# Fifth pair of a two-way recurrence two slots earlier in a 60-slot schedule

## The chip, the cores and the metric

One core of a Trainium2 chip runs the whole program. The metric is the device time of the program in microseconds (us); lower is better. Engines: TensorE (PE) multiplies matrices, VectorE (DVE) does elementwise work and scans, ScalarE (ACT) does activations, GpSimd (POOL) a few small things, and SyncE (SP) issues the DMAs.

## What is computed

```
x = x + conv_attention(group_norm(x))      # 8 images, 96 channels, 64 x 64
x = x + rwkv(group_norm(x))

rwkv:  k, v, r = xs @ Wk, xs @ Wv, xs @ Wr          # xs: 4096 tokens x 96 channels
       x_bi = 0.5 * (scan(k, v) + flip(scan(flip(k), flip(v))))
       h = layer_norm(sigmoid(r) * x_bi) * ln_g + ln_b
       out = h @ Wo
```

The first line holds a 1x1 convolution, a 3x3 depthwise convolution for q, k and v, a softmax over the 24 x 24 products of the channels of a head, and a second depthwise convolution of the attended v. `scan` is a numerically stable weighted running mean over the 4096 tokens, which is done forwards and backwards.

## The kernel before

The 4096 pixels of an image are 8 chunks of 512. Image b goes through two phases, and the phases of neighbouring images run side by side in one **step**: step s does the convolutions and the attention of image s (`b0` in the code), the recurrence of image s-1 (`b1`), the last pairs of the recurrence of image s-2 (`b2`), and the first group norm of image s+1 (`bn`). Steps 1 to 7 have a convolution and a recurrence; step 8 has only the recurrence of the last image, with a table of its own (`ALONE`), and step 0 only a convolution.

A step is written out by hand in 60 **slots** (0 to 59). Every engine runs the same loop over the slots and issues in each slot what tables of numbers put there; each engine runs its own instructions strictly in that order and waits on semaphores for the others. On TensorE, slots 0 to 32 each make one 128-pixel block of q and k (21 matmuls, L612) and add it to the Gram matrix of q and k (L659, L660); slots 33 to 42 make 5 chunks of v in halves of 10 and 11 matmuls; slots 43 to 58 make the 8 output chunks of the second convolution in the same halves.

The attention between them is a latency chain, table `ATT`, one link to a slot: norms from the Gram matrix (DVE, slot 34), a matmul and the logits (PE L691, DVE L1159 to L1168, slot 35), softmax (ACT L862, DVE L1171 and L1173, slot 36), two factor products (PE L694, L695, slot 37), their scaling and spreading over the taps (DVE L1178, L1179, slot 37), the matrices (PE L699, slot 38), their largest element (DVE L1184 to L1189, PE L703, DVE L1191 to L1196, slot 39), and the split in two halves of 16 bits (ACT L868, DVE L1200, slot 40), after which SP packs the matrices with five DMAs (L476 to L479).

The recurrence takes the chunks in **pairs**: pair j is chunk j forwards and chunk 7-j backwards. Table `BESIDE` holds the slot in which each pair starts and, for each link of the pair's chain, how many slots later it comes: running maximum (`max`, DVE L1329, L1332), difference (`diff`, L1340), five activations (`exp`, ACT L951 to L957), a scan of the weights (`scan`, DVE L1287 to L1296), three products (`weigh`, L1303 to L1306), a scan of the values (`sums`, L1312), `num` (L1318), `den` (ACT L943, L945), `y` (L1270, and L1276 for j of 4 and more). The pairs 4 to 7 also finish the tokens of both directions: `r` (PE L747), `sigmoid` (ACT L936, with a table load before and after it), the gate product (`gate`, DVE L1265), centring (`centre`, PE L733), `square` (ACT L929), variance (`var`, PE L725), `rstd` (ACT L914, L916), `norm` (DVE L1260), the output matmul (`wo`, PE L713) and the sum into x (`last`, DVE L1250). Within a slot an engine issues in the order group norms, convolution and attention, recurrence of b2, recurrence of b1; and within the recurrence of one image last, norm, gate, y, scan, weigh, sums, num, max, diff on DVE, and rstd, square, sigmoid, den, exp on ACT.

k, v, r and the variance of all pairs share one pair of banks of PSUM (`PROJ`), so each of these matmuls waits until the one before it was read. The depthwise taps of 24 rows of v are done on DVE in two rounds of 8 slots (`TAP_SLOT`, L1127), two instructions to a slot. The first group norm of the next image ends with three small instructions of DVE in slot 26 (L1065 to L1069); the q and k block of slot 27 needs the bank that they read.

Of the kernel before, what the change touches and what calls it, by code (L numbers as in the profile page):

```python
# [40 lines left out]
NCH = N // CHUNK  # L41
# [31 lines left out]
PAIRS = NCH  # L73
HALF = NCH // 2
# [8 lines left out]
SLOTS = CSLOT[-1] + 2  # L83
PERIOD = SLOTS + 1
UNIT_SLOT = [6, 7, 20, 21]
TAP_SLOT = [9, 23]
TAP_PARTS = 8


BESIDE = dict(pairs=[9, 17, 24, 31, 38, 44, 51, 60], max=0, diff=1, exp=2, scan=4, weigh=5, sums=6, den=6, num=7, y=8, r=8,  # L90
              sigmoid=9, gate=10, centre=11, square=12, var=13, rstd=14, norm=15, wo=16, last=17)
ALONE = dict(pairs=[7, 13, 19, 25, 31, 37, 43, 49], max=0, diff=0, exp=2, scan=5, weigh=5, sums=8, den=6, num=8, y=9, r=5,
             sigmoid=7, gate=10, centre=10, square=11, var=12, rstd=13, norm=13, wo=14, last=16)

# [21 lines left out]

ATT = dict(norms=34, logits=35, softmax=36, factors=37, taps=37, matrices=38, largest=39, split=40)
GN2 = dict(stats=0, mean=1, spread=2, var=3, scale=4, bias=5, copied=6, r=20)  # L120
GN1 = dict(stats=20, mean=23, spread=24, var=25, scale=26)
STREAM = 2
STATS_SLOT = [3, 6, 12, 16]
LOAD_SLOT = [0, 1, 5, 8, 14, 18, 48, 51]
KEEP_SLOT = 22
SPLIT_SLOT = [45, 48, 51, 54]
# [3 lines left out]
def ring():  # L130

    items = [item for i in range(NQ) for item in
             [("q", i)] + [("g2", 0)] * (i == GN2["mean"]) + [("g1", 0)] * (i == GN1["mean"]) +
             [("v", u) for u in range(UNITS) if UNIT_SLOT[u] == i]]
    where, before_it, last = {}, {}, {}
    for item in items:
        if item[0] in ("g1", "g2"):
            bank = 2
        else:
            at = item[1] if item[0] == "q" else UNIT_SLOT[item[1]]  # L140
            busy = GN2["mean"] < at <= GN2["copied"] or GN1["mean"] < at <= GN1["scale"]
# [5 lines left out]
RING_BANK, RING_BEFORE = ring()  # L147


class Image:  # L150
# [24 lines left out]
def before(b):  # L175

    return not isinstance(b.n, int) or b.n > 0
# [8 lines left out]
def build(nc, x, params, setup_params, dw_qkv, pix_mask_in, out):  # L186
    ctx = ExitStack()
    with ctx:
# [111 lines left out]
        def lnu(b, j):  # L300
            return HALF * b + j - HALF
# [276 lines left out]
        def _(pe):  # L578
# [5 lines left out]
            def group_var(g, b):  # L584
                s, c = G[g], 2 * g
                pe.wait_ge(s["t"], b + 1)
                pe.matmul(GN_BANK[g][0:C, c + 1:c + 2], gavg, gn[g][:, 3:4], start=True, stop=True).then_inc(s["var"], 1)

            def project_kv(b, n, times):

                j, which, d = n // 4, n % 4 // 2, n % 2
                if n == 0:
                    pe.wait_ge(kvr_ready, 2 * b + 1)
                if times is ALONE:
                    if n == 0:
                        pe.wait_ge(bias_sb, b + 1)
                    if j:
                        pe.wait_ge(kv_evac, NCH * b + n // 2 - 1)
                else:
# [105 lines left out]
            def recurrence(b, slot, times, nxt=None):  # L705
                j = at(slot, times, "wo", HALF)
                if j is not None:
                    for d in range(2):
                        if d == 0 and final(times, j):
                            pe.wait_ge(hn_first, 1)  # L710
                        elif d == 1 or not final(times, j):
                            pe.wait_ge(hn_ready, lnu(b, j) + 1)
                        pe.matmul(bank[6 + d][0:C, :], woG[:], sq[:, d * CHUNK:(d + 1) * CHUNK],  # L713
                                  start=True, stop=True).then_inc(wo_done, 1)
                j = at(slot, times, "var", HALF)
                if j is not None:
                    if times is ALONE:
                        pe.wait_ge(ln_var, lnu(b, j))
                    pe.wait_ge(gate_ready, lnu(b, j) + 1)
                    for d in range(2):  # L720
                        if d == 0 and final(times, j):
                            pe.wait_ge(sq_first, 1)
                        elif d == 1 or not final(times, j):
                            pe.wait_ge(sq_ready, lnu(b, j) + 1)
                        pe.matmul(bank[4 + d][0:C, :], chan_avg, sq[:, d * CHUNK:(d + 1) * CHUNK],  # L725
                                  start=True, stop=True).then_inc(var_done, 1)
                j = at(slot, times, "centre", HALF)
                if j is not None:
                    pe.wait_ge(h_ready, lnu(b, j) + 1)
                    if j > HALF or before(b):  # L730
                        pe.wait_ge(fin, lnu(b, j))
                    for d in range(2):
                        pe.matmul(bank[6 + d][0:C, :], center, hbuf[:, d * CHUNK:(d + 1) * CHUNK],  # L733
                                  start=True, stop=True).then_inc(hc_done, 1)
                j = at(slot, times, "r", HALF)
                if j is not None:
                    if j == HALF:
                        pe.wait_ge(kvr_ready, 2 * b + 2)
                        pe.wait_ge(kv_evac, NCH * (b + 1))
                    elif times is ALONE:  # L740
                        pe.wait_ge(gate_ready, lnu(b, j))
                    else:
                        pe.wait_ge(ln_var, lnu(b, j))
                    if j == PAIRS - 1 and nxt is not None:
                        pe.wait_ge(kv_evac, NCH * nxt + 2)
                    for d in range(2):
                        pe.matmul(side(LONE_R if times is ALONE else PROJ, d), kvr_scaled[:, QK:QK + C], xslot(b, chunk_of(j, d)),  # L747
                                  start=True, stop=True).then_inc(r_proj, 1)

            def step(b0, b1, b2, bn):  # L750
                times = BESIDE if b0 is not None else ALONE
                for slot in slots_of(b0, times):
# [32 lines left out]
                    if b2 is not None:  # L785
                        recurrence(b2, slot + PERIOD, BESIDE, b1 if b0 is not None else None)
                    if b1 is not None:
                        recurrence(b1, slot, times)
# [680 lines left out]
```

## Time and profile before

| what | value |
|---|---|
| time, median of 3 runs | 1953.13 us (1946.67 to 1953.38) |
| the profiled execution: its time | 1950.03 us |
| its span, first to last instruction | 1948.1 us |
| steps 1 to 7 in it | 201.1 to 1746.1 us, seven steps of 204 to 226 us |
| PE busy | 1580.0 us (81%) |
| DVE busy | 1507.2 us (77%) |
| ACT busy | 1000.3 us (51%) |
| mean granted clock of TensorE | 0.92 of full speed |

The times lie 1.9 us above the span in the profiled execution. Where a step is walked through below it is step 4 (convolution of image 4, recurrence of image 3), which runs from 855.84 to 1079.91 us.

### The profile page before, as it was taken

Reading aid. Unit: us, or ns where it says so; the run is one execution under the profiler, and the core shown is the slowest. Engines: PE = TensorE matmul, PEld = TensorE weight load, DVE = VectorE, ACT = ScalarE, POOL = GpSimd, SP = SyncE. Lnnn points to the kernel's source line nnn. Section 1 sums busy time; section 2 is a strip of 40 time slices with the busy share of each in tenths; the row PEclk is TensorE's granted clock in tenths of the full one; section 3 lists DMA queues with packets and bytes.
Section 4 is the critical chain, followed back from the end, with each engine's and each line's share of the span. In section 5 each row is a group of like instructions: output and inputs, shape, how many; then the busy total and the mean of one; then the engine's idle time right before and its main releaser. Section 6 shows DMA issues by size and latency. Waiting matters only on the chain. (4 is left out here: it accounts for less than half of the span.)

```text
span 1948.1 us, 26400 instructions
## 1 busy us (share of the span) xinstructions
PE 1580.0 (81%) x9860; PEld 1046.1 (54%) x9860; DVE 1507.2 (77%) x2073; ACT 1000.3 (51%) x1205; POOL 38.5 (2%) x37
## 2 busy tenths in 40 slices
PE   0799988899878998888888998799888999786235
PEld 0795775467744675456743676346753677432011
DVE  5324487987889788887879778897888878898896
ACT  1222354655546554655546555555546555356465
POOL 5000000000000000000000000000000000000000
PEclk9999998999998999889998999899998999987557
DMA  3203110220212120220211111121202102100001
GB/s 83 78 26 81 52 50 23 66 60 24 60 36 72 33 74 20 59 65 17 66 39 54 56 49 34 51 62 37 66 23 58 36 6 61 31 2 20 12 0 32
DMA packets 41075, 86.47 MB, mean 44 GB/s; under 512 B 11857, under 2 KB 18801, under 8 KB 38641
## 3 DMA queue, kind: packets, MB, share of 16 engines
q1 hardware_dynamic: 40944, 84.73, 16.0%
q8 instruction: 82, 1.34, 0.3%
q14 instruction: 49, 0.39, 0.1%
HBM read 36.19 MB, written 12.58 MB: 25 GB/s over the span
## 5 line engine op out<-in xcount | busy, mean ns | idle before, releaser
L612 PE MATMUL banks<-wq_a,x_a 128*128 128x192 f16 (+1 forms) x2376 | 420.7, 248 | 49.0 <-DVE cols L1415 29.9
L612 PE MATMUL banks<-wq_b,x_b 128*128 128x192 f16 (+1 forms) x2376 | 420.2, 248 | 0.0
L856 ACT ACTIVATE qkT<-banks,pix_mask 128x192 f32<-128x192 f32 (+1 forms) x264 | 109.2, 417 | 437.8 <-PE banks L612 437.7
L612 PEld LDWEIGHTS banks<-wq_a,x_a 128*128 128x128 f16 (+1 forms) x2376 | 237.8, 100 | 80.5 <-issue 48.9
L612 PEld LDWEIGHTS banks<-wq_b,x_b 128*128 128x128 f16 (+1 forms) x2376 | 235.8, 99 | 34.3 <-issue 33.8
L612 PE MATMUL banks<-v_a,a_a 128*96 128x512 f16 x576 | 227.9, 396 | 0.0
L612 PE MATMUL banks<-v_b,a_b 128*96 128x512 f16 x576 | 225.9, 392 | 0.0
L1296 DVE TENSOR_TENSOR_SCAN q_run<-ax,q_run,bx 96x512 f32<-96x512 f32 x128 | 157.2, 1268 | 71.4 <-ACT ax L957 67.8
L733 PE MATMUL banks<-hbuf,par 96*96 96x512 f32 x128 | 84.6, 796 | 121.4 <-DVE hbuf L1265 121.4
L604 PE MATMUL banks<-xs,kvr_scaled 96*96 96x512 f32 x256 | 130.6, 637 | 48.4 <-ACT kv L846 40.9
L1127 DVE SCALAR_TENSOR_TENSOR v_acc<-xn_m,dws,v_acc 96x378 f32<-96x378 f32 (+3 forms) x256 | 139.9, 594 | 26.5 <-ACT v_acc L884 26.5
L1332 DVE TENSOR_TENSOR_SCAN o_run<-cols,o_run,kv 96x512 f32<-96x512 f32 x128 | 157.2, 1268 | 2.3
L1312 DVE TENSOR_TENSOR_SCAN p_run<-ax,p_run,bx 96x512 f32<-96x512 f32 x128 | 156.6, 1264 | 0.0
L612 PE MATMUL banks<-x_a,wq_a 128*96 128x512 f16 x360 | 146.6, 407 | 0.0
L612 PE MATMUL banks<-x_b,wq_b 128*96 128x512 f16 x360 | 145.4, 404 | 0.0
L951 ACT ACTIVATE bx<-dk,cols 96x1024 f32<-96x1024 f32 x64 | 73.5, 1148 | 131.1 <-DVE dk L1340 100.4
L659 PE MATMUL banks<-qkT 128*96 128x192 f32 x528 | 132.0, 331 | 7.0 <-ACT qkT L856 7.0
L943 ACT ACTIVATE rden<-q_run 96x1024 f32<-96x1024 f32 x64 | 67.5, 1055 | 106.7 <-DVE q_run L1304 106.7
L612 PEld LDWEIGHTS banks<-v_b,a_b 128*96 128x96 f16 x576 | 73.4, 127 | 73.5 <-issue 25.1
L612 PEld LDWEIGHTS banks<-v_a,a_a 128*96 128x96 f16 x576 | 73.6, 128 | 72.1 <-issue 22.9
L612 PE MATMUL banks<-wq_c,x_c 96*128 96x192 f16 (+1 forms) x792 | 110.2, 247 | 0.0
L733 PEld LDWEIGHTS banks<-hbuf,par 96*96 96x96 f32 x128 | 23.9, 206 | 159.0 <-DVE hbuf L1265 133.0
(179 smaller groups left out, 2798.0 us busy)
## 6 DMA issues: line engine op xcount, KB each, us to landing
xst<-x SPq DMA_DIRECT2D x56, 384.0 KB, 3.7
xs<-x SPq DMA_DIRECT2D x15, 768.0 KB, 7.2
x_b<-x_a SPq DMA_DIRECT2D x32, 195.0 KB, 2.5
x_c<-low SPq DMA_DIRECT2D x96, 65.0 KB, 2.0
out<-xs SPq DMA_DIRECT2D x8, 768.0 KB, 4.3
out<-xs SPq DMA_DIRECT2D x14, 384.0 KB, 4.0
v_b<-v_a SPq DMA_DIRECT2D x16, 195.0 KB, 2.5
v_c<-low SPq DMA_DIRECT2D x48, 65.0 KB, 2.1
```

Source lines behind the costliest of these rows:

```text
L604: pe.matmul(side(proj_of(times, which), d), kvr_scaled[:, which * C:(which + 1) * C], xslot(b, chunk_of(j, d)), start=True, stop=True).the ...
L612: mm = pe.matmul(dst, stationary, moving, start=(i == 0), stop=(i == n - 1))
L659: pe.matmul(GRAM[0:C, 0:QK], r[:, 0:C], r[:, 0:QK], start=(i == 0), stop=False)
L733: pe.matmul(bank[6 + d][0:C, :], center, hbuf[:, d * CHUNK:(d + 1) * CHUNK], start=True, stop=True).then_inc(hc_done, 1)
L856: act.activation(qkT[0:m, i % QRING, :], QBANK[RING_BANK["q", i]][0:m, 0:QK], ACT.Copy, scale=pix_mask[0:m, i:i + 1]).then_inc(qk_evac, 1)
L943: act.activation(halves(rden[:]), before_t(q_run), ACT.Ln).then_inc(ln_den, 1)
L951: act.activation(bx[:], dk[:], ACT.Relu, bias=rw, scale=-1.0)
L1127: dve.scalar_tensor_tensor(out=acc, in0=src, scalar=dws[:, t:t + 1], in1=acc, op0=ALU.mult, op1=ALU.add).then_inc(taps_done[u % 2], 1)
L1296: dve.tensor_tensor_scan(after_t(q_run, d), direction(ax, d), direction(bx, d), start(q_run, d), ALU.mult, ALU.add).then_inc(q_ready, 1)
L1312: dve.tensor_tensor_scan(after_t(p_run, d), direction(ax, d), direction(bx, d), start(p_run, d), ALU.mult, ALU.add).then_inc(p_ready, 1)
L1332: dve.tensor_tensor_scan(after_t(o_run, d), rw.to_broadcast([C, CHUNK]), kslice(b, 0, j, d), start(o_run, d), ALU.add, ALU.max).then_inc(o ...
```

## The change

The fifth pair (j = 4) starts at slot 36 in place of 38, and all its links but the gate product and the centring come two slots earlier. For the pairs 4 to 7 the gate product comes 11 slots after the start in place of 10 and the centring 12 in place of 11; so for the fifth pair these two come one slot earlier (47 and 48) and for the others one slot later. The second round of taps runs in slots 24 to 31 in place of 23 to 30, and its copies follow one slot later. The factor products of the attention stand at slot 36 in place of 37 on TensorE. Two instructions of statistics of the next image stand at slot 4 in place of 6. The waits for the shared banks are written from a table (`shared_banks`, `banks_free`) that lists the uses in the order of the slots and waits for the reader of the use before, in place of conditions written by hand.

```
-TAP_SLOT = [9, 23]
+TAP_SLOT = [9, 24]
...
-BESIDE = dict(pairs=[9, 17, 24, 31, 38, 44, 51, 60], max=0, diff=1, exp=2, scan=4, weigh=5, sums=6, den=6, num=7, y=8, r=8,
-              sigmoid=9, gate=10, centre=11, square=12, var=13, rstd=14, norm=15, wo=16, last=17)
+BESIDE = {'pairs': [9, 17, 24, 31, 36, 44, 51, 60], 'max': 0, 'diff': 1, 'exp': 2, 'scan': 4, 'weigh': 5, 'sums': 6, 'den': 6, 'num': 7, 'y': 8, 'r': 8, 'sigmoid': 9, 'gate': 11, 'centre': 12, 'square': 12, 'var': 13, 'rstd': 14, 'norm': 15, 'wo': 16, 'last': 17}
...
-ATT = dict(norms=34, logits=35, softmax=36, factors=37, taps=37, matrices=38, largest=39, split=40)
+ATT = {'norms': 34, 'logits': 35, 'softmax': 36, 'factors': 36, 'taps': 37, 'matrices': 38, 'largest': 39, 'split': 40}
...
-STATS_SLOT = [3, 6, 12, 16]
+STATS_SLOT = [3, 4, 12, 16]
...
+            def banks_free(b, use, alone=False):
+
+                mine = [u for u, _ in SHARED].index(use)
+                for k in range(1, len(SHARED)):
+                    (kind, i), lag = SHARED[mine - k]
...
+                if kind == "kv":
+                    pe.wait_ge(kv_evac, NCH * image + i + 1)
+                elif kind == "var":
+                    pe.wait_ge(ln_var, HALF * image + i - HALF + 1)
+                else:
+                    pe.wait_ge(gate_ready, HALF * image + i - HALF + 1)
...
-                    if which or j:
-                        pe.wait_ge(kv_evac, NCH * b + n // 2)
-                    if which == 0 and j < 2 and before(b):
-                        pe.wait_ge(ln_var, HALF * b - 1 + j)
+                elif d == 0:
+                    banks_free(b, ("kv", n // 2))
```

Three places of the order show what moves; the rows are those of step 6, and the other steps have the same.

The first is DVE from the softmax product (L1173, L1203 after) to the spreading over the taps and what follows it. Before:

```order
L1173 TENSOR_SCALAR bd<-logits,att 96x96
L1303 TENSOR_TENSOR bx<-bx,kv 96x1024
L1304 SCALAR_TENSOR_TENSOR q_run<-ex,q_run 96x2x512
L1306 SCALAR_TENSOR_TENSOR ex<-ex,kv 96x1024
L1178 TENSOR_SCALAR m<-banks,cols 96x96
L1179 TENSOR_TENSOR xn_m<-banks,par 96x864
L1217 SCALAR_TENSOR_TENSOR low<-banks,v_a 96x8x64
L1312 SCALAR_TENSOR_TENSOR p_run<-ax,p_run,bx 96x512 x2
L1318 TENSOR_TENSOR p_run<-ex,p_run 96x2x512
L1329 COPY o_run<-o_run 96x2
L1332 SCALAR_TENSOR_TENSOR o_run<-cols,o_run,kv 96x512 x2
```

The same place on DVE in the changed kernel:

```order
L1203 TENSOR_SCALAR bd<-logits,att 96x96
L1333 TENSOR_TENSOR bx<-bx,kv 96x1024
L1334 SCALAR_TENSOR_TENSOR q_run<-ex,q_run 96x2x512
L1336 SCALAR_TENSOR_TENSOR ex<-ex,kv 96x1024
L1359 COPY o_run<-o_run 96x2
L1362 SCALAR_TENSOR_TENSOR o_run<-cols,o_run,kv 96x512 x2
L1208 TENSOR_SCALAR m<-banks,cols 96x96
L1209 TENSOR_TENSOR xn_m<-banks,par 96x864
L1247 SCALAR_TENSOR_TENSOR low<-banks,v_a 96x8x64
L1342 SCALAR_TENSOR_TENSOR p_run<-ax,p_run,bx 96x512 x2
L1370 TENSOR_TENSOR dk<-kv,o_run 96x1024
L1348 TENSOR_TENSOR p_run<-ex,p_run 96x2x512
```

The running maximum of the fifth pair (o_run) now stands ahead of the attention's two products (m, xn_m), and its difference (dk) ahead of the largest element of the matrices, where it stood behind it.

The second is ACT from the reciprocal weights of the fourth pair (rden) on. Before:

```order
L945 ACTIVATE rden<-rden 96x1024
L898 ACTIVATE v_a<-banks 96x8x64
L868 ACTIVATE a_a<-banks,att 96x480
L868 ACTIVATE a_a<-banks,att 96x384
L951 ACTIVATE bx<-dk,cols 96x1024
L952 ACTIVATE ax<-dk,cols 96x1024
L954 ACTIVATE ex<-dk,par 96x1024
L956 ACTIVATE bx<-bx 96x1024
L957 ACTIVATE ax<-ax 96x1024
L898 ACTIVATE v_a<-banks 96x8x64 x2
```

The same place on ACT in the changed kernel:

```order
L975 ACTIVATE rden<-rden 96x1024
L981 ACTIVATE bx<-dk,cols 96x1024
L982 ACTIVATE ax<-dk,cols 96x1024
L984 ACTIVATE ex<-dk,par 96x1024
L986 ACTIVATE bx<-bx 96x1024
L987 ACTIVATE ax<-ax 96x1024
L928 ACTIVATE v_a<-banks 96x8x64
L898 ACTIVATE a_a<-banks,att 96x480
L898 ACTIVATE a_a<-banks,att 96x384
L928 ACTIVATE v_a<-banks 96x8x64
```

The five activations of the fifth pair now stand ahead of the copy of v chunk 5 (the first v_a) and of the split of the attention's matrices (a_a); they stood behind both.

The third is DVE at slots 22 to 24, on the way to the group norm of the next image. Before:

```order
L1306 SCALAR_TENSOR_TENSOR ex<-ex,kv 96x1024
L1127 SCALAR_TENSOR_TENSOR v_acc<-xn_m,dws,v_acc 96x6x63 x2
L1312 SCALAR_TENSOR_TENSOR p_run<-ax,p_run,bx 96x512 x2
L1127 SCALAR_TENSOR_TENSOR v_acc<-xn_m,dws,v_acc 96x384 x2
L1318 TENSOR_TENSOR p_run<-ex,p_run 96x2x512
```

The same place on DVE in the changed kernel:

```order
L1336 SCALAR_TENSOR_TENSOR ex<-ex,kv 96x1024
L1342 SCALAR_TENSOR_TENSOR p_run<-ax,p_run,bx 96x512 x2
L1157 SCALAR_TENSOR_TENSOR v_acc<-xn_m,dws,v_acc 96x6x63 x2
L1348 TENSOR_TENSOR p_run<-ex,p_run 96x2x512
```

One pair of tap instructions (v_acc) no longer stands ahead of the scan of the values; the round ends one slot later.

## Rows read from the trace of the kernel before

**Rows 1.** Step 4, sum of steps 1-7: length, busy PE, PEld, DVE, ACT, POOL, clock, DMA

```profile
855.84:1079.91 224.07, 196.13 (x1232) 130.63 (x1233) 182.50 (x254) 124.30 (x150) 1.78 (x3) 0.94 0.18 49
...
sum 1544.97, PE 1346.14 PEld 902.92 DVE 1260.22 ACT 842.89 POOL 11.94; mean PE 192.31 PEld 128.99 DVE 180.03 ACT 120.41 POOL 1.71
```

**Rows 2.** Waits in steps 1 to 7: who waited for whom, us, times, longest

```profile
PE banks L733 <- DVE hbuf L1265: 52.3, 12, 7.6
...
DVE low L1217 <- ACT v_a L898: 31.6, 7, 4.5
...
PE banks L703 <- DVE bd L1189: 26.3, 7, 4.5
...
PE banks L612 <- DVE gn L1069: 14.2, 6, 2.4
```

**Rows 3.** PE in step 4 in order of time: start, duration, idle before

```profile
990.51 0.41 PE L694 MATMUL banks<-bd,wkpT 96*96 96x96 f32 x2 [0.64 <-DVE bd L1173]
...
995.13 1.69 PE L699 MATMUL banks<-xn_m,m 96*96 96x480 f32 x4 [1.63 <-DVE xn_m L1179]
1003.48 0.63 PE L703 MATMUL banks<-bd,ones 96*96 96x96 f32 x2 [4.47 <-DVE bd L1189]
1022.67 1.88 PE L747 MATMUL banks<-xs,kvr_scaled 96*96 96x512 f32 x4
1037.62 3.73 PE L733 MATMUL banks<-hbuf,par 96*96 96x512 f32 x4 [6.27 <-DVE hbuf L1265]
```

**Rows 4.** DVE in step 4, in the same columns

```profile
990.19 0.27 DVE L1173 TENSOR_SCALAR bd<-logits,att 96x96 f32<-96x96 f32 x1
...
999.41 2.46 DVE L1332 TENSOR_TENSOR_SCAN o_run<-cols,o_run,kv 96x512 f32<-96x512 f32 x2
...
1006.57 1.22 DVE L1340 TENSOR_TENSOR dk<-kv,o_run 96x1024 f32<-96x1024 f32 x1
...
1013.45 0.69 DVE L1217 SCALAR_TENSOR_TENSOR low<-banks,v_a 96x512 f16<-96x512 f32 x1 [4.51 <-ACT v_a L898]
...
1036.34 1.22 DVE L1265 TENSOR_TENSOR hbuf<-hbuf,gate 96x1024 f32<-96x1024 f32 x1 [2.80 <-ACT gate L936]
...
1037.81 2.46 DVE L1296 TENSOR_TENSOR_SCAN q_run<-ax,q_run,bx 96x512 f32<-96x512 f32 x2
```

**Rows 5.** DVE at the end of step 4, in the same columns

```profile
1064.29 1.28 DVE L1250 SCALAR_TENSOR_TENSOR xs<-banks,cols,xs 96x1024 f32<-96x1024 f32 x1 [1.43 <-PE banks L713]
...
1078.40 0.75 DVE L1227 SCALAR_TENSOR_TENSOR xs<-banks,att,xs 96x512 f32<-96x512 f32 x1 [0.73 <-PE banks L612]
```

**Rows 6.** ACT in step 4, in the same columns

```profile
1004.82 1.12 ACT L868 ACTIVATE a_a<-banks,att 96x480 f16<-96x480 f32 x2 [9.41 <-DVE att L1196]
1007.82 1.15 ACT L951 ACTIVATE bx<-dk,cols 96x1024 f32<-96x1024 f32 x1 [1.87 <-DVE dk L1340]
...
1011.89 1.04 ACT L957 ACTIVATE ax<-ax 96x1024 f32<-96x1024 f32 x1
1012.84 0.58 ACT L898 ACTIVATE v_a<-banks 96x512 f16<-96x512 f32 x1
```

**Rows 7.** SP packing the attention's matrices: step 4; all steps, with KB and landing

```profile
1007.15 1.95 SPq L479 DMA_DIRECT2D a_c<-a_a  x3
...
a_c<-a_a SPq DMA_DIRECT2D x24, 18.0 KB, 1.8
```

**Rows 8.** PE at the start of step 5

```profile
1089.13 1.96 PE L733 MATMUL banks<-hbuf,par 96*96 96x512 f32 x4 [1.02 <-DVE hbuf L1265]
```

**Rows 9.** DVE and PE around the group norm of the next image, step 4

```profile
944.82 1.12 DVE L1127 SCALAR_TENSOR_TENSOR v_acc<-xn_m,dws,v_acc 96x378 f32<-96x378 f32 x2
...
958.99 0.24 PE L612 MATMUL banks<-wq_a,x_a 128*128 128x192 f16 x1 [2.39 <-DVE gn L1069]
```

**Rows 10.** Two stretches of step 4: length, PE busy, granted clock, DMA

```profile
1002.30:1009.10 6.80, 5.62 (x15) 0.50 0.08 19
1036.40:1043.20 6.80, 5.58 (x9) 0.50 0.26 69
```

More of the change, by code:

```diff
@@ L114, in final @@
     return times is ALONE and j == PAIRS - 1
-ATT = dict(norms=34, logits=35, softmax=36, factors=37, taps=37, matrices=38, largest=39, split=40)
+ATT = {'norms': 34, 'logits': 35, 'softmax': 36, 'factors': 36, 'taps': 37, 'matrices': 38, 'largest': 39, 'split': 40}
 GN2 = dict(stats=0, mean=1, spread=2, var=3, scale=4, bias=5, copied=6, r=20)
-GN1 = dict(stats=20, mean=23, spread=24, var=25, scale=26)
+GN1 = {'stats': 20, 'mean': 23, 'spread': 24, 'var': 25, 'scale': 26}
 STREAM = 2
-STATS_SLOT = [3, 6, 12, 16]
+STATS_SLOT = [3, 4, 12, 16]
 LOAD_SLOT = [0, 1, 5, 8, 14, 18, 48, 51]
@@ L147, with shared_banks @@
 RING_BANK, RING_BEFORE = ring()
+def shared_banks():
+    uses = []
+    for j, p in enumerate(BESIDE["pairs"]):
+        if j < HALF:
+            uses += [(p - 3 + w, 0, ("kv", 2 * j + w)) for w in range(2)]
+        else:
+            uses += [(p + BESIDE["var"], 1, ("var", j)), (p + BESIDE["r"], 3, ("r", j))]
+    uses.sort(key=lambda u: (u[0] % PERIOD, u[1] if u[1] == 0 or u[0] >= PERIOD else u[1] + 4))
+    return [(use, slot // PERIOD) for slot, _, use in uses]
+SHARED = shared_banks()
 class Image:
@@ L587, in group_var @@
                 pe.matmul(GN_BANK[g][0:C, c + 1:c + 2], gavg, gn[g][:, 3:4], start=True, stop=True).then_inc(s["var"], 1)
+            def banks_free(b, use, alone=False):
+                mine = [u for u, _ in SHARED].index(use)
+                for k in range(1, len(SHARED)):
+                    (kind, i), lag = SHARED[mine - k]
+                    ago = lag - SHARED[mine][1] + (1 if k > mine else 0)
+                    if not (ago > 0 and not before(b)) and not (alone and ago < 0 and kind == "kv"):
+                        break
+                else:
+                    return
+                image = b - ago
+                if kind == "kv":
+                    pe.wait_ge(kv_evac, NCH * image + i + 1)
+                elif kind == "var":
+                    pe.wait_ge(ln_var, HALF * image + i - HALF + 1)
+                else:
+                    pe.wait_ge(gate_ready, HALF * image + i - HALF + 1)
             def project_kv(b, n, times):
@@ L598, in project_kv @@
                         pe.wait_ge(kv_evac, NCH * b + n // 2 - 1)
-                else:
-                    if which or j:
-                        pe.wait_ge(kv_evac, NCH * b + n // 2)
-                    if which == 0 and j < 2 and before(b):
-                        pe.wait_ge(ln_var, HALF * b - 1 + j)
+                elif d == 0:
+                    banks_free(b, ("kv", n // 2))
                 pe.matmul(side(proj_of(times, which), d), kvr_scaled[:, which * C:(which + 1) * C], xslot(b, chunk_of(j, d)),
@@ L718, in recurrence @@
                         pe.wait_ge(ln_var, lnu(b, j))
-                    pe.wait_ge(gate_ready, lnu(b, j) + 1)
+                    else:
+                        banks_free(b, ("var", j), nxt is None)
                     for d in range(2):
@@ L741, in recurrence @@
                         pe.wait_ge(gate_ready, lnu(b, j))
[L742 to L745, printed above, removed]
+                    if times is not ALONE:
+                        banks_free(b, ("r", j), nxt is None)
                     for d in range(2):
@@ L787, in step @@
                     if b1 is not None:
-                        recurrence(b1, slot, times)
+                        recurrence(b1, slot, times, b0)
                     if bn is not None:
```

## The prediction

> **What bounds the kernel now.** I read the busy time by step first [rows 1]. Steps 1 to 7 take 1545.0 us of the span, and in them PE is busy for 1346.1 us and DVE for 1260.2 us. Neither is full: PE stands for 28 us of a step ((1545.0 - 1346.1) / 7). The list of waits in the same steps says for whom [rows 2]: for the gate product of DVE (52.3 us), for the largest element of the attention's matrices (26.3 us), and for the group norm of the next image (14.2 us in six waits). DVE for its part stands 31.6 us for copies of v by ACT.
>
> The timelines of step 4 show how these hang together. PE waits three times along the attention (0.64, 1.63 and 4.47 us) and then 6.27 us in front of the centring of pair 4 [rows 3]. DVE works back to back through this stretch but for 4.51 us in front of the low part of a v chunk, and 2.80 us in front of the gate product [rows 4]. The 4.51 us have their cause on ACT: the five activations of pair 4 run from 1007.82 to 1012.93, and the copy of v that DVE needs stands behind them [rows 6]. DVE's next work, the scan of pair 4, waits with it. So from the softmax to the end of the step DVE sets the pace, held up twice by ACT, and PE follows it.
>
> **The taps.** One pair of tap instructions leaves the work that stands ahead of the group norm of the next image. The pair takes 1.12 us, about 1.05 from its start to the next one's, and PE's block of slot 27 waits 2.39 us for that norm [rows 9]. DVE is saturated there, so the wait falls to about 1.3: **1.05 us a step, in the six steps that have a next image** [rows 2]. The pair comes back in slot 31, where a wait of DVE for the copies of the taps covers part of it; if that cover is missing, it is 1.05 us ahead of the attention's norms, which PE does not wait for now. Bounds: 0 and 1.1.
>
> **The factor products.** They stand one half chunk earlier on PE, about 2.2 us (the second factor and a half of 11 matmuls fill the time from 990.9 to the wait of 1.63 us before 995.13, 2.6 us; the half moved has 10). The softmax product that they need ends at 990.46 as before [rows 4], so PE waits some 2.8 us in place of 0.64 and does the half chunk behind it. That costs PE nothing as long as a later wait takes it up.
>
> **Pair 4 in the attention.** On DVE everything between the softmax product and the end of the first scan of pair 5 (1037.81 + 2.46 = 1040.3) is the same work in another order. So its gain is the change in DVE's idle time, now 4.51 + 2.80 = 7.3 us [rows 4]. Walked through with the durations of the rows:
> The maximum of pair 4 (2.46 and a copy, 2.6 together) now stands ahead of the products that PE's matrices wait for, so these start at 997.7 in place of 995.13. The difference (1.2) now stands ahead of the largest element, so L703 starts at 1004.7 in place of 1003.48, and the scale of the split is there at 1006.0 in place of 1004.8.
> ACT can begin the five activations when the difference of pair 4 and the numerator of pair 3 are done. Both stand ahead of the largest element, which DVE reaches at 1001.9 + 1.2 = 1003.1. They take 5.1 us, to 1008.2. The copy of v chunk 5 is queued behind them (0.6, to 1008.8), then the split (1.1, to 1009.9) [rows 6]. DVE, ready at 1006.0, stands for that copy: **2.8 us idle in place of 4.51.**
> The split and its packing: the last DMA was issued 3.2 us after the split ended (1009.1 against 1005.9) and lands 1.8 later [rows 6, 7], so the first output chunk can start at 1014.9. From there PE has six half chunks (13.8) and the r product of pair 4 (1.9), and reaches the centring of pair 4 at 1030.6.
> The r product stands two slots earlier, so the sigmoid is ready long before DVE wants it and the 2.80 us go. With 7.3 - 2.8 = 4.5 us won the gate product ends at 1033.1 in place of 1037.6, and PE waits 2.5 us for it in place of 6.27.
> What is late next is pair 5: its difference ends four instructions (3.7 us) ahead of the gate product's end, at 1029.4; ACT's five activations follow, to 1034.5, and DVE stands 1.4 us for them. Idle after: 2.8 + 1.4 = 4.2. **Gain 3.1 us a step**, in all seven. Bounds: 0 (below), and 7.3, no idle left (above).
>
> **The end of the step.** The output product of pair 4 stands two slots earlier, at 52, so that DVE's 1.43 us in front of `last`, and the 0.73 us in front of the last chunk of x [rows 5], go, since PE is no longer behind. I take 1.4 and half of 0.73: **1.8 us in the six steps with a next image.** Bounds 0 and 2.2.
>
> **The gate product one slot on.** For pair 6 it leaves slot 1 for slot 2, behind the difference of pair 7 and the two small instructions of the second group norm. PE's centring stands behind the norm's second matmul then, and its wait of 1.02 us [rows 8] goes; ACT gets pair 7 a product (1.2) earlier. I take **1.0**; bounds 0 and 1.3.
>
> **At no cost.** The waits of the shared banks name the same readers, written in another way. The statistics in slot 4 (two short instructions) come ahead of three products of pair 7, and DVE waits for PE soon after, in slots 6 to 8. The copies of the taps move by one slot and their DMAs on SP with them; they are wanted at slot 43.
>
> **The clock.** TensorE's granted clock was 0.50 of full, the lower of its two levels (1.2 of 2.4 GHz), in the 6.8 us around and after the 4.47 us wait, and again after the 6.27 us wait [rows 10]. The waits along the attention stay, and one of about 3 us appears at slot 0, where PE will wait for DVE. A stretch of half that length at half rate (3.4 us, an estimate) costs 1.7; I charge 0.6 a step, since most of it falls in time in which PE waits anyway: -3.6 in all.
>
> **Sum.** 1.05 + 3.1 + 1.8 + 1.0 = 6.95 us in six steps, 41.7; 3.1 in step 7; less 3.6: 41 us. The profiled execution took 1950.0, so 1909; the median of the runs, 1953.1, lies 3.1 above it, so **1912 us** for the median, 2.1% faster.
>
> **The rivals.**
> *ACT becomes the bound (chance 0.22).* The five activations now stand between DVE and the split, and every us by which they start or end late is idle time of DVE. For it: ACT stood 9.41 us for the scale before the split [rows 6], time that is gone now. Against: ACT is busy 124 of 224 us [rows 1]. If it takes the 3.1 us back, 3.85 a step stay: 23 us less the clock's 3.6, about 1933 us (1925 to 1943).
> *Only the taps help (0.08).* If PE's own work sets the length of the step, only what shortens a wait ahead of slot 33 counts: 1.05 x 6 = 6, 1947 us, no change that can be told. The 28 us in which PE stands in a step speak against it. That the change does nothing at all is in this case.
> *The clock stays low (0.10), slower.* Three waits of 2 to 3 us stand close together along the attention, then one for the packing. PE's work from the factors (990.5) to the first output chunk is 16.7 us at full rate (six half chunks of 2.3; 0.6, 1.7 and 0.6 of the attention, [rows 3]) and 33.4 at half, to 1023.9; that is 9.0 late, of which the wait for the gate product covers 2.5. The 6.5 left eat nearly the whole gain of 6.95, so the kernel gets slower when half rate holds for more than some 35 us a step; at 45 us it loses 5 a step, 1988 us. Against it: rows 10 show 6.8 us after a wait of 4.47, the longest so far in the attention, and the longest of the new waits is about 2.8.
> The Trainium skill, "TensorE: Matmul & The Clock Gate", Part 1, says that the throttled state is the default and that activity releases it; "Why this matters for your kernels" on the same page advises against idle gaps between bursts of matmuls. By that rule a change that adds a wait to the attention should pay for it in clock; the 0.50 after both long waits agrees with it, and by it alone the rival above would be likelier than I make it.
> *More than the sum (0.05).* The clock costs nothing and DVE loses its last idle time: 1895 to 1902.
>
> **Numbers.** The forecast has 0.55, with a range of its own of 1902 to 1924. A measurement of this kernel can tell about 0.5% (10 us) from no change. Faster by more: 0.55 + 0.22 + 0.05 = 0.82; within: 0.08; slower: 0.10. The range that leaves out 2 in 10 reaches from the better case over the forecast to the end of the first rival: 1895 to 1943.
>
> **What the changed profile would show.** PE's waits: about 1.3 in front of slot 27; 2.8, 2.0 and 2.8 along the attention; 2.5 in front of the centring of pair 4; some 3 in slot 0. DVE: 2.8 idle in front of the low part of v chunk 5, none before the gate product, 1.4 before the scan of pair 5. Step 4 takes about 217 us in place of 224. The prediction is wrong if DVE idles more than 7 us between the softmax and pair 5's scan, or if PE's clock stays at 0.50 for tens of us a step.

## The result, and the profile after

| | before | after |
|---|---|---|
| median of the runs | 1953.26 us (1946.67 to 1955.71, 4 runs) | 1896.25 us (1893.84 to 1899.13, 4 runs) |
| profiled execution, its span | 1950.03, 1948.1 us | 1893.84, 1891.9 us |
| steps 1 to 7 | 1545.0 us | 1489.3 us |
| mean granted clock | 0.920 | 0.933 |

The ratio is 0.9718, with a 95% interval of 0.9695 to 0.9742: 57 us faster, where the forecast had 41. The direction was right, and the time lies inside the range at its better end, in the region of the rival "more than the sum" (1895 to 1902) and outside the likeliest case's own range of 1902 to 1924.

The lines of the changed kernel are those of before plus 30 in the code of the slots (the mask of the gate product, L1265, is L1295; the centring, L733, is L765; the convolutions, L612, are L643). Step 4 now runs from 829.2 to 1046.2 us. Its row and the sum over steps 1 to 7 (length, busy PE, PEld, DVE, ACT, POOL, clock), against [rows 1]:

```profile
829.20:1046.20 217.00, 192.71 (x1232) 128.66 (x1232) 182.21 (x253) 123.62 (x150) 1.79 (x3) 0.96 0.19 51
...
sum 1489.30, PE 1328.84 PEld 891.91 DVE 1256.05 ACT 839.55 POOL 11.96; mean PE 189.83 PEld 127.42 DVE 179.44 ACT 119.94 POOL 1.71
```

The seven steps are 55.7 us shorter. DVE does the same work (1256 against 1260 us busy), so its idle time fell by 51.5, from 284.7 to 233.3. PE is busy for 17.3 us less with the same matmuls, which is work that ran at the higher clock, and idle for 38.4 less.

The waits of the same seven steps, against [rows 2]:

```profile
DVE q_run L1326 <- ACT ax L987: 82.6, 35, 6.7
...
PE banks L765 <- DVE hbuf L1295: 21.8, 10, 3.4
DVE low L1247 <- ACT v_a L928: 20.8, 7, 3.1
...
PE banks L734 <- DVE bd L1219: 20.4, 7, 2.9
...
PE banks L643 <- DVE gn L1099: 7.9, 6, 1.3
```

The last four are shorter; the wait for the gate product fell most (52.3 to 21.8). The first one grew: DVE now stands 82.6 us for ACT's activations in front of its scans of the weights, where it stood 54.0, and this is its longest wait in all. PE in step 4, from slot 27 over the factor products to the centring of pair 4, and the first centring of step 5, against [rows 3, 8, 9]:

```profile
931.45 0.24 PE L643 MATMUL banks<-wq_a,x_a 128*128 128x192 f16 x1 [1.34 <-DVE gn L1099]
...
963.08 0.58 PE L725 MATMUL banks<-bd,wkpT 96*96 96x96 f32 x2 [2.84 <-DVE bd L1203]
...
970.25 1.69 PE L730 MATMUL banks<-xn_m,m 96*96 96x480 f32 x4 [0.34 <-DVE xn_m L1209]
977.04 0.63 PE L734 MATMUL banks<-bd,ones 96*96 96x96 f32 x2 [2.91 <-DVE bd L1219]
...
1005.58 1.96 PE L765 MATMUL banks<-hbuf,par 96*96 96x512 f32 x4 [3.11 <-DVE hbuf L1295]
...
1057.66 1.96 PE L765 MATMUL banks<-hbuf,par 96*96 96x512 f32 x4 [0.23 <-DVE hbuf L1295]
```

DVE in step 4, against [rows 4]:

```profile
962.76 0.27 DVE L1203 TENSOR_SCALAR bd<-logits,att 96x96 f32<-96x96 f32 x1
...
973.08 1.20 DVE L1370 TENSOR_TENSOR dk<-kv,o_run 96x1024 f32<-96x1024 f32 x1
...
981.23 0.69 DVE L1247 SCALAR_TENSOR_TENSOR low<-banks,v_a 96x512 f16<-96x512 f32 x1 [2.89 <-ACT v_a L928]
...
1004.32 1.20 DVE L1295 TENSOR_TENSOR hbuf<-hbuf,gate 96x1024 f32<-96x1024 f32 x1
...
1007.19 2.46 DVE L1326 TENSOR_TENSOR_SCAN q_run<-ax,q_run,bx 96x512 f32<-96x512 f32 x2 [1.52 <-ACT ax L987]
...
1029.77 1.26 DVE L1280 SCALAR_TENSOR_TENSOR xs<-banks,cols,xs 96x1024 f32<-96x1024 f32 x1
```

DVE stands 2.89 us for the copy of v (2.8 forecast), nothing in front of the gate product, and 1.52 in front of the scan of pair 5 (1.4 forecast). From the softmax product to the end of that scan it takes 46.9 us, where [rows 4] give 50.1 (1037.81 + 2.46 - 990.19): 3.2 less, for a forecast of 3.1. At the end of the step the sum into x (last row) waits for nothing, where it waited 1.43 [rows 5]. ACT shows why 2.9 us stay; against [rows 6]:

```profile
975.51 1.15 ACT L981 ACTIVATE bx<-dk,cols 96x1024 f32<-96x1024 f32 x1 [8.01 <-DVE p_run L1348]
...
979.59 1.04 ACT L987 ACTIVATE ax<-ax 96x1024 f32<-96x1024 f32 x1
980.53 0.57 ACT L928 ACTIVATE v_a<-banks 96x512 f16<-96x512 f32 x1
```

ACT stood 8.01 us idle, then did the five activations, and the copy of v waited behind them. And PE's clock in two stretches of step 4 and one of step 5, against [rows 10]:

```profile
963.20:966.60 3.40, 3.40 (x11) 1.97 (x12) 3.36 (x5) 1.22 (x2) 0.00 (x0) 0.50 0.00 0
976.80:980.20 3.40, 3.16 (x9) 1.79 (x10) 0.79 (x5) 3.40 (x4) 0.00 (x0) 0.50 0.00 0
...
1219.20:1226.00 6.80, 5.70 (x10) 2.20 (x11) 5.28 (x8) 4.62 (x5) 0.00 (x0) 0.50 0.47 131
```

The lower level (1.2 GHz) still follows PE's waits along the attention of step 4, in two stretches of 3.4 us where it was one of 6.8. In front of the centring it comes in step 5, around a wait of 3.37 us, and not behind the 3.11 us of step 4 (1.00 from 1002 to 1012 us). Over steps 1 to 7 the clock stood at this level for 160.4 us before and stands there for 99.0 after.

### The profile page after: what moved, and what is told of

It is laid out like the page before. It is cut to its first block and busy times, and to the rows that moved or that the text cites. A ratio compares the mean times of both kernels' runs of the same rounds, so it can differ in the third digit from the quotient of the medians.

```text
span 1891.9 us, 26388 instructions
## 1 busy us (share of the span) xinstructions
PE 1561.0 (83%) x9860; PEld 1034.0 (55%) x9860; DVE 1502.8 (79%) x2073; ACT 996.3 (53%) x1205; POOL 38.5 (2%) x37
## 5 line engine op out<-in xcount | busy, mean ns | idle before, releaser
L643 PE MATMUL banks<-wq_a,x_a 128*128 128x192 f16 (+1 forms) x2376 | 415.7, 247 | 52.4 <-DVE cols L1445 29.9
L643 PE MATMUL banks<-wq_b,x_b 128*128 128x192 f16 (+1 forms) x2376 | 415.2, 246 | 0.0
L643 PEld LDWEIGHTS banks<-wq_a,x_a 128*128 128x128 f16 (+1 forms) x2376 | 235.8, 99 | 86.3 <-issue 48.1
L643 PEld LDWEIGHTS banks<-wq_b,x_b 128*128 128x128 f16 (+1 forms) x2376 | 234.1, 99 | 32.9 <-issue 32.8
L643 PE MATMUL banks<-v_a,a_a 128*96 128x512 f16 x576 | 224.4, 390 | 0.1
L643 PE MATMUL banks<-v_b,a_b 128*96 128x512 f16 x576 | 223.0, 387 | 0.0
L765 PE MATMUL banks<-hbuf,par 96*96 96x512 f32 x128 | 81.7, 773 | 88.1 <-DVE hbuf L1295 87.9
L643 PE MATMUL banks<-x_a,wq_a 128*96 128x512 f16 x360 | 150.3, 417 | 3.2 <-DVE low L1247 3.2
L643 PE MATMUL banks<-x_b,wq_b 128*96 128x512 f16 x360 | 149.4, 415 | 0.0
L643 PEld LDWEIGHTS banks<-v_a,a_a 128*96 128x96 f16 x576 | 72.0, 125 | 69.2 <-issue 19.9
L643 PE MATMUL banks<-wq_c,x_c 96*128 96x192 f16 (+1 forms) x792 | 109.4, 246 | 0.0
L643 PEld LDWEIGHTS banks<-v_b,a_b 128*96 128x96 f16 x576 | 72.2, 125 | 67.5 <-issue 17.9
L635 PEld LDWEIGHTS banks<-xs,kvr_scaled 96*96 96x96 f32 x256 | 38.9, 170 | 95.5 <-ACT kv L876 46.9
```

What stands on the lines that cost most here:

```text
L643: mm = pe.matmul(dst, stationary, moving, start=(i == 0), stop=(i == n - 1))
```

## The experiments

**First four: one part alone, one part undone, PE kept busy.**

The taps alone, in the kernel before:

```
-TAP_SLOT = [9, 23]
+TAP_SLOT = [9, 24]
```

> The kernel before with nothing changed but the second round of taps, one slot later. The forecast's term: PE's wait in front of slot 27 falls from 2.4 to about 1.3 us, the steps 2 to 6 are 1.05 us shorter each, about 6 us in all, near 1947 against 1953. Rival: in the changed kernel slot 33 begins 3.8 us earlier in a step than before, and the forecast had 2.05 for that (taps 1.05, gate product 1.0). If the taps give all of it, this run gains 20 to 23 us, near 1931, and slot 33 begins 3.8 us earlier here too.

Measured: 1939.77 us, ratio 0.9954 (0.9938 to 0.9970). Steps 1 to 7 take 1534.0, 11.0 less. Neither 6 nor 20; what the wait of slot 27 lost is as forecast (14.2 to 7.9 us in all), and the rest is taken apart below. By far the most of it (12.4 us) comes ahead of the attention's softmax, where the changed kernel gained 19.7, so the taps do not give all of that either.

The gate product undone, in the changed kernel:

```
-'gate': 11, 'centre': 12
+'gate': 10, 'centre': 11
```

> The changed kernel with the gate product and the centring of all pairs one slot earlier again (links 10 and 11). The forecast's term: 1.0 us a step, 6 us, near 1902 against 1896, with PE's wait of about 1 us before the first centring of a step back. Rival: the gate product gives what is missing in the stretch before slot 33 (2.8 of 3.8 us a step), and the waits of VectorE for the sigmoid come back: 2.8 x 6 = 17 us and more, 1913 or above.

Measured: 1905.61 us, ratio 0.9776 (0.9738 to 0.9814); steps 1 to 7 take 1500.5, 11.2 more than after. Between the two.

The fifth pair undone, in the changed kernel:

```
-'pairs': [9, 17, 24, 31, 36, 44, 51, 60]
+'pairs': [9, 17, 24, 31, 38, 44, 51, 60]
```

> The changed kernel with the fifth pair at slot 38 again (its gate product at 49, centring at 50), all else as changed. The forecast's terms: 3.1 us in seven steps and 1.8 in six are lost, 32.5 us, near 1929 against 1896. Rival (the clock): with the pair the long waits of PE late in the step come back, and with them the half-rate stretches of 6.8 us that the changed kernel no longer has; PE was busy 17.3 us less in steps 1 to 7 after the change, so 32.5 + 17 = 50 us are lost, near 1946. PE's busy time in steps 1 to 7 tells them apart: 1329 us in the forecast's case, as after the change, 1346 in the rival's.

Measured: 1900.93 us, ratio 0.9754 (0.9718 to 0.9790); steps 1 to 7 take 1496.6, 7.3 more than after, and PE is busy 1323.9 us, less than after. Both expectations fell: undoing the pair, the main part of the change and of my sum, costs 5 to 7 us in place of 32 to 50. The taps alone and the two returns (11, 9 and 5 us) do not add up to 57, so either the rest sat in the factors and the statistics, or the parts free the same waits.

PE kept busy, in the kernel before: the first matmul of a half chunk is issued again, with the same result.

```
+for _ in range(again):
+    pe.matmul(dst, terms[0][0], terms[0][1], start=True, stop=True)
...
+{(6, 0): 10}.get((i, half), 0)               # v chunk 6, slot 39
+{(3, 0): 20, (5, 0): 9}.get((i, half), 0)    # output chunks 3 and 5, slots 49 and 53
```

> The kernel before with useless work put into PE's three longest waits of a step: the first matmul of a half chunk is issued again 10, 20 and 9 times ahead of the waits in slots 39, 49 and 54 (39 x 0.22 = 8.5 us a step, into waits of 4.5, 6.3 and 3.1). Nothing else changes, and VectorE's work is the same. If VectorE's order alone sets the length of the step (the forecast's view), the time stays, 1953 within 5. If the half-rate stretches that follow these waits cost time themselves, they go with the waits, and what PE lost in them comes back: up to 3.4 us of work for each 6.8 us stretch, and up to 17 us in all, near 1936. If the filling comes late, the time grows by up to 5 us a step.

Measured: 1947.68 us, ratio 0.9989 (0.9972 to 1.0006). Step 0, which has no such waits, pays for most of the filling (150.2 us against 142.5, 7.7 of 8.6); steps 1 to 7 take 1535.6, 9.4 less than before. Step 5 (length, busy PE, ..., clock; the clock is the first number behind the brackets) shows the clock nearly at full:

```profile
1081.90:1303.70 221.80, 198.38 (x1271) 133.14 (x1272) 184.96 (x257) 124.26 (x150) 1.78 (x3) 0.98 0.18 49
...
sum 1535.60, PE 1375.73 PEld 927.68 DVE 1259.59 ACT 842.81 POOL 11.93; mean PE 196.53 PEld 132.53 DVE 179.94 ACT 120.40 POOL 1.70
```

The filling is 39 x 0.22 x 7 = 60 us of PE's work, and PE is busy only 29.6 longer: some 30 us of its other work ran faster. The steps got 9.4 us shorter. So of what half rate costs PE, about a third reached the time of the kernel before. It did so mainly at the end of the step, where DVE waits for the output matmul of pair 4: from the first product of pair 5 (L1303) to its end the steps are 12.2 us shorter, and up to there 2.8 longer. Step 4, before and with PE kept busy, on PE and on DVE behind it:

```profile
1060.52 3.73 PE L713 MATMUL banks<-sq,woG 96*96 96x512 f32 x4 [3.14 <-DVE sq L1260]
...
1065.53 1.96 PE L717 MATMUL banks<-sq,woG 96*96 96x512 f32 x4 [1.17 <-DVE sq L1264]
...
1067.78 1.27 DVE L1254 SCALAR_TENSOR_TENSOR xs<-banks,cols,xs 96x1024 f32<-96x1024 f32 x1
```

At full rate the same matmuls take half the time, and DVE's 1.43 us in front of `last` and 0.73 us in front of the last chunk of x [rows 5] are gone, with the pair still at slot 38. In the seven steps DVE's waits in front of `last` fall from 65.0 us in 19 waits to 53.1 in 13.

**Second four: each part alone.** The theory after the first four is that the pair and the gate product free the same wait of DVE; the rival, that the parts add up.

> The kernel before with the fifth pair at slot 36 and nothing else (all its links two slots earlier, the gate product too; the waits of the shared banks in the new writing). In the changed kernel the pair's return to slot 38 cost only about 5 us. Forecast's terms for the pair: 3.1 us in seven steps and 1.8 in six, 32.5 us, near 1918. Theory now (the parts replace one another): the pair and the gate product free the same wait, so each alone gains 20 us or more, and the second of them little: 1915 to 1931. Rival (the parts add up): the pair is worth the 5 us that its return cost, 1946.

Measured (pairs 36 and the new writing of the waits): 1915.93 us, ratio 0.9821 (0.9801 to 0.9840).

> The kernel before with the gate product and the centring of all pairs one slot later and nothing else. The forecast's term: 6 us, near 1945. Theory now (the parts replace one another): 20 us or more, 1931 or less, with VectorE's waits for the sigmoid (30.0 us in steps 1 to 7 before) gone here already. Rival (the parts add up): the 9 us that its return cost, 1942.

Measured (gate 11, centre 12; the waits of the shared banks in the new writing here too): 1914.45 us, ratio 0.9809 (0.9792 to 0.9827).

> The kernel before with the factor products of the attention at slot 36 in place of 37 and nothing else. The forecast: nothing, 1951 within 5; PE waits 2.8 us in place of 0.64 in front of them, and what follows takes it up. If the parts add up, the factors and the statistics together hold the 31 us that the taps (9), the gate product (9) and the pair (5) leave of 54, and most of that here: 1925 to 1935, with PE's wait for the largest element down from 4.5 to 2.5 us.

Measured (factors 36 and nothing else): 1955.45 us, ratio 1.0011 (0.9997 to 1.0024).

> The kernel before with two instructions of statistics at slot 4 in place of 6 and nothing else. The forecast: nothing, 1951 within 5. If the parts add up, it may hold up to 15 us, near 1936, and it would show in the stretch of the step before slot 14.

Measured (`STATS_SLOT = [3, 4, 12, 16]` and nothing else): 1950.08 us, ratio 0.9996 (0.9984 to 1.0008).

The rival fell: the pair alone gives 36 us and the gate product alone 38, each two thirds of the whole, and the factors and the statistics nothing that can be told. One more rival has to be met here: both runs, and the one of the two together below, hold the new writing of the waits for the shared banks, which no run has alone, so the times by themselves would also fit a gain of some 31 us in that writing. The code speaks against it: written out for the tables of before and for the pair at slot 36, in steps 1 to 7, the old and the new conditions make every one of these matmuls wait for the same semaphore at the same count; only waits that an earlier one already covers drop out. The wait that both free is seen on DVE. Before the change (waits of DVE in steps 1 to 7):

```profile
DVE hbuf L1265 <- ACT gate L936: 30.0, 13, 4.0
...
DVE gn L1065 <- PE banks L587: 16.2, 7, 3.5
```

With the pair alone:

```profile
DVE low L1247 <- ACT v_a L928: 21.3, 7, 3.1
DVE gn L1095 <- PE banks L603: 16.2, 7, 3.5
...
DVE hbuf L1295 <- ACT gate L966: 8.8, 6, 1.5
```

With the gate product alone no wait for the sigmoid is left, and that for the group norm falls, while that for the copy of v stays:

```profile
DVE low L1247 <- ACT v_a L928: 31.6, 7, 4.5
...
DVE gn L1095 <- PE banks L603: 4.8, 2, 3.0
```

There are two ways out of the 2.80 us in front of the gate product of pair 4. The pair's way is to have the sigmoid earlier. The gate product's way is to let other work by; this is step 5 of that kernel:

```profile
1235.12 2.46 DVE L1326 TENSOR_TENSOR_SCAN q_run<-ax,q_run,bx 96x512 f32<-96x512 f32 x2 [0.17 <-ACT ax L987]
...
1238.74 1.20 DVE L1295 TENSOR_TENSOR hbuf<-hbuf,gate 96x1024 f32<-96x1024 f32 x1
```

The scan of pair 5 needs no sigmoid and stood behind the gate product in its slot, held up with it. One slot later the gate product stands behind the scan, which covers the wait.

**Third: the two together, PE kept busy after the change, a later sum.**

> The kernel before with the fifth pair at slot 36 and the gate product and centring one slot later; taps, factors and statistics stay as before. The pair alone gave about 35 us, the gate product alone 37. If they add up, 1952 - 72 = 1880. If they free the same waits of VectorE in slots 48 and 55, the two together give what the changed kernel gave less the 9 us of the taps: 45 us, near 1907, and VectorE's idle time in step 5 is some 30 us, near that of the gate product alone (31.5), not 21.

Measured: 1909.98 us, ratio 0.9793 (0.9772 to 0.9814). They overlap: 42 us together, not 74 (this kernel, too, has the new writing of the waits). Steps 1 to 7 take 1510.1 us with the pair, 1507.9 with the gate product, 1503.3 with both. DVE's idle time there is 251.7, 249.2 and 245.9, against 284.7 before.

Useless work in the changed kernel (10 and 12 matmuls again, in steps 1 to 7 only):

```
+{(6, 0): 10}.get((i, half), 0) if before(b) else 0    # v chunk 6, slot 39
+{(2, 0): 12}.get((i, half), 0) if before(b) else 0    # output chunk 2, slot 47
```

> The changed kernel with useless work ahead of two of PE's waits in steps 1 to 7: the first matmul of a half chunk is issued 10 times more in slot 39 and 12 times more in slot 47 (22 x 0.22 = 4.8 us a step, into waits of 2.9 and 3.1 us). Two half-rate stretches of a step, 3.4 us near slot 40 and 6.8 us after slot 48, follow these waits. If half rate costs time by itself, up to 1.7 + 3.4 us a step come back, 10 to 30 us in all: 1866 to 1886. If VectorE alone sets the length of the step, nothing changes: 1896 within 4.

Measured: 1893.15 us, ratio 0.9699 (0.9686 to 0.9713), which overlaps that of the changed kernel.

```profile
sum 1488.40, PE 1338.16 PEld 901.63 DVE 1255.98 ACT 839.09 POOL 11.93; mean PE 191.17 PEld 128.80 DVE 179.43 ACT 119.87 POOL 1.70
```

The filling is 22 x 0.22 x 7 = 34 us and PE is busy 9.3 longer, so 25 us of its work were won back; the steps are 0.9 shorter. After the change half rate costs the kernel nothing that can be told; that PE's waits for DVE behind it take it up is the reading, and no row here shows it step by step.

A later sum into x, in the changed kernel:

```
-'last': 17
+'last': 18
```

> The changed kernel with the sum into x (link last) one slot later, 18 for 17. After the change VectorE's longest waits of a step are the two for the output matmul of the pairs 6 and 7, 6.3 us in slot 8 and 2.9 in slot 17. If VectorE's idle time is worth time wherever it lies, most of the 9 us a step go, 30 to 50 us: 1846 to 1866. If PE sets the pace in slots 0 to 20 (it waits there 5 to 6 us of 78), these waits cost nothing, and the time stays within 4 of 1896.

Measured: 1891.62 us, ratio 0.9688 (0.9671 to 0.9705). The wait for the output matmul falls from 6.3 to 2.7 us in slot 8 and goes in slot 17, new waits of 2.8 and 1.9 come up in slots 11 and 18, and steps 1 to 7 take 1485.8 us, 3.5 less. Idle time of DVE in slots 0 to 20, where PE sets the pace, is nearly worthless: it moved rather than went (233.3 us in the seven steps after the change, 228.1 here).

**Last: the wait that the change left.** ScalarE's copy of v chunk 5 comes ahead of the five activations; ACT stood idle there for 8.01 us.

```
+'last': 18
...
-if slot == VSLOT[i - TAPPED] + 2:
+if slot == VSLOT[i - TAPPED] + (1 if i == 5 else 2):
```

> The changed kernel with the sum into x one slot later, as in the run before (1892), and ScalarE's copy of v chunk 5 one slot earlier, so that it stands ahead of the fifth pair's five activations and not behind them. VectorE's wait of 3.0 us for that copy goes; what waits next is the low half of the attention's matrices, for the split that still stands behind the activations, 1.8 us. If the five activations hold up VectorE here and VectorE sets the pace from slot 36 on, 3.0 - 1.8 = 1.2 us come back in each of seven steps: about 1884. If PE sets the pace here, 1892 within 4.

Measured: 1876.49 us, ratio 0.9618 (0.9604 to 0.9631), the fastest of all, 20 us below the changed kernel for both edits, clear of its interval, and 15 below the run before. The copy, the first activation and the split in step 5 on ACT:

```profile
1175.61 0.59 ACT L928 ACTIVATE v_a<-banks 96x512 f16<-96x512 f32 x1 [2.49 <-PE banks L643]
1181.13 1.15 ACT L981 ACTIVATE bx<-dk,cols 96x1024 f32<-96x1024 f32 x1 [4.93 <-DVE p_run L1348]
...
1186.15 1.10 ACT L898 ACTIVATE a_a<-banks,att 96x480 f16<-96x480 f32 x2
```

And DVE's remaining wait there, in steps 1 to 7:

```profile
DVE a_b L1230 <- ACT a_a L898: 12.1, 7, 1.8
```

The 21.3 us that DVE waited for this copy in the run before are gone and 12.1 for the split have come, 9.2 less for an expected 8.4. The steps won 13.7 (1485.8 to 1472.1), and PE's busy time fell by 13.0 with it. Of the 13.7, 8.6 lie between the softmax product and the first product of pair 5, where the edit is, as expected. The other 5 lie ahead of the softmax, where nothing was edited; whether clock or chance gave them was not separated.

## Why the prediction was right, and where its terms were off

Put in the forecast's own order, with the lengths of steps 1 to 7:

| term | forecast | measured |
|---|---|---|
| pair 4 in the attention, and the end of the step | 32.5 | 34.9 (before to pair alone) |
| gate product one slot on | 6.0 | 6.8 (pair to pair with gate product) |
| taps; factors and statistics at nothing | 6.3 | 14.0 (from there to after); taps alone 11.0 |
| clock | -3.6 | not negative (below) |
| sum | 41 | 55.7 |

One profile of each stands behind these lengths, and the runs of before spread over 9 us beside the result and over 15 beside the first four experiments, so a difference of 3 us between cells means little.

The same gains by the place in the step, with a cut at the softmax product (L1173) and at the first product of pair 5 (the L1303 behind its scan), between which DVE has the same work in every run. In step 4 the three parts took 134.35, 51.24 and 38.48 us before and 133.56, 48.05 and 35.39 after. Gains in us, sums of steps 1 to 7:

| part of the step | forecast | before to after | pair alone | gate product alone | both | taps alone |
|---|---|---|---|---|---|---|
| start to softmax product | 12.3 | 19.7 | 1.2 | 7.6 | 6.0 | 12.4 |
| to the first product of pair 5 | 21.7 | 22.1 | 20.3 | 20.2 | 22.1 | 0.5 |
| to the end | 10.8 | 13.9 | 13.4 | 9.2 | 13.6 | -1.8 |

The middle row is the overlap: either edit gives about 20 us there, and both together no more than 22. It also shows where the sum fell short of 55.7: 7.4 us ahead of the softmax, 3.1 at the end, 0.4 between them, and the 3.6 charged for the clock.

**What held.** That DVE's order sets the pace from the softmax on, and that its idle time there is the measure (but for its wait for the output matmul near the end of the step, see the clock below). The walk gave 2.8 and 1.4 us for the waits that would stay, the rows show 2.89 and 1.52, and 3.1 us won where the rows give 3.2. PE's waits came out at 1.34 in slot 27 (1.3 forecast), 2.84 and 2.91 along the attention (2.8 and 2.8), 3.11 in front of the centring (2.5), 0.34 in front of the matrices (2.0; the half chunks ahead of them ran partly at half rate and used most of the wait up), and about 2 in slot 0 of most steps (3).

**The gate product was priced in its place in the sum and not by itself.** "I take 1.0; bounds 0 and 1.3" fits (6.8 for 6.0) only behind the pair. Alone it gives 38 us, of which the forecast's mechanism (a wait of 1.02 us of PE at the start of the step) can explain at most the 7.6 ahead of the softmax. The forecast did not look at the product with the pair left at slot 38, where it falls from slot 48 to 49 and so behind the scan of pair 5. So the forecast credited the pair with a gain that either edit brings; the total hides the error, and only the two runs of one part each show it.

**The taps were mis-sized: 1.05 us a step, 11.0 us in seven steps measured.** The wait in slot 27 lost 6.3 us, as said. In the kernel before, steps 1, 2 and 5 also have a stretch at the lower clock behind that wait, which with the taps alone is gone in all three. Up to the softmax product these three won 2.5, 2.9 and 4.2 us, and steps 3, 4 and 6, without such a stretch, 0.9, 0.5 and 2.6; so half rate is a likely part of the rest, and step 6 shows that it is not all of it. Three stretches of before, each behind this wait, in steps 2, 4 and 5 (length, busy PE, ..., clock):

```profile
507.30:510.70 3.40, 3.40 (x22) 3.25 (x23) 2.62 (x7) 2.84 (x3) 0.00 (x0) 0.51 0.00 0
...
959.20:962.60 3.40, 3.40 (x42) 3.40 (x40) 2.62 (x7) 2.94 (x4) 0.00 (x0) 1.00 0.00 0
1183.20:1186.60 3.40, 3.21 (x21) 3.00 (x22) 2.63 (x8) 3.02 (x4) 0.00 (x0) 0.50 0.00 0
```

With the taps alone, the same place of step 5:

```profile
1173.00:1179.00 6.00, 6.00 (x54) 4.90 (x53) 4.75 (x9) 4.20 (x6) 0.00 (x0) 1.00 0.01 1
```

And the pair of tap instructions came back where DVE had idle time: its wait for the logits' row (L1159) fell from 23.7 to 16.8 us in steps 1 to 7. That cover was named in the forecast, but for the copies of the taps alone. The 3 us between 11.0 and 14.0 lie inside the spread; whether the factors or the statistics give something beside the other parts was not run.

**The clock had the wrong sign.** I charged 0.6 us a step for new waits. The new waits did bring half rate (963.2 and 976.8 above), though no more of it along the attention of step 4 than the old ones (6.8 us). Elsewhere it went: in step 4 the stretches of 6.8 us from 1036.4 and from 1060.3 leave one of 3.4 (1021.2). The second of these, over the output matmul of pair 4, is not in the forecast, which put DVE's wait there down to the slot of that matmul alone; keeping PE busy removed the wait with the slot unchanged, so how much of the 13.9 us at the end of the step is order and how much is clock stays open. PE's busy time fell by 17.3 us and the mean clock rose from 0.920 to 0.933. How much of this reached the time: where PE was kept busy, 30 us of PE's work won back were worth 9.4 before the change, and 25 were worth 0.9 after it. At those rates the 17.3 us are worth 1 to 5 (an estimate), so the term should have been between +1 and +5 in place of -3.6. That is 4 to 9 of the 15 us by which the sum fell short, and part of it is the clock that the other terms' rows already hold.

**The rivals.** "The clock stays low" fell: no half rate for tens of us a step. "Only the taps help" fell with the pair's 36 us. "ACT becomes the bound" had its mechanism right and its size small: the copy of v behind the five activations holds DVE up by 2.89 us, as the forecast itself had it, and moving that copy came with some 15 us (1891.62 to 1876.49). DVE's waits for ACT in front of the scans of the weights grew beside it, by 28.6 us (54.0 to 82.6), which ate part of what the other waits gave. "More than the sum" came nearest, and with half its reason: the clock cost nothing that can be told after the change, but DVE kept idle time (35 us in step 4: 217.0 less the 182.2 in which it is busy). The Trainium skill, "TensorE: Matmul & The Clock Gate", "Why this matters for your kernels", advises against idle gaps between bursts of matmuls. The trace agrees in part: gaps of 2.84 and 2.91 us in step 4 were followed by 0.50, the one of 3.11 was not. The change removed longer gaps than it made.

## What to carry to other kernels

An edit's price in a sum holds only behind the edits that stand ahead of it: where two edits shorten one wait, price each alone as well as both, or the credit goes to the wrong one. An instruction that waits for another engine in an engine's strict order holds up what is queued behind it, so moving it behind one piece of independent work can be worth as much as having its input earlier. When a wait is shortened, look at once for what now stands between the producer and its consumer: here a 0.6 us copy behind 5 us of activations, on an engine that had just idled for 8 us.

## What the runs showed of the hardware

Half rate costs PE work, and in these runs the kernel mainly where another engine waited for that work: in step 4 of the kernel before the output matmul of pair 4 took 3.73 us in place of 1.96, with DVE standing 1.43 us behind it. Step 5 of the kernel before, whose clock of 0.94 stands against 0.98 with PE kept busy (fence of that run):

```profile
1079.90:1305.50 225.60, 196.03 (x1233) 130.61 (x1232) 185.09 (x257) 124.26 (x150) 1.78 (x3) 0.94 0.18 48
```

The step got 3.8 us shorter (225.6 to 221.8), the most of the seven. The Trainium skill, "TensorE: Matmul & The Clock Gate", "Terms", puts the penalty at the throttled time times the missing share of the clock; by that the rise from 0.94 to 0.98 would be worth 9 us (0.04 x 225.6, an estimate). The measurement gives less than half. The likely reason is that an engine that waits for another behind a slow stretch makes up for the stretch in that wait.

In slot 27, waits of 2.38 and 2.39 us were followed by half rate in steps 2 and 5, and waits of the same 2.38 and 2.39 us were not in steps 3 and 4, so the length of a wait alone doesn't tell whether half rate follows it.
